# Opening of an attention stage: which of VectorE's early tasks comes first

## The edit

Three events of the plan change places: score 1 comes ahead of qr on VectorE; the row numbers move behind the exponentials of step 2; the second batch's statistics move from step 0 to step 2. No instruction is added or removed.

```diff
--- before.py
+++ after.py
@@ -101,7 +101,7 @@
     for i in range(1, TB):
         put(("delta", 0, i))
     at(0, ("job", "v", 0))
-    at(1, ("job", "k", 0, 1), ("kb", 0, 1))
+    at(1, ("ids", 0), ("job", "k", 0, 1), ("kb", 0, 1))
     at(2, ("job", "t1", 0, 1))
     at(3, ("job", "t2", 0, 1), ("q", 0, 1), ("xbo", 0))
     at(16, ("job", "wo", 0))
@@ -109,7 +109,7 @@
     for b in range(1, B):
         base = per * (b - 1)
         first = 3 if b == 1 else 0
-        at(base if b == 1 else base - 1, ("stats", b))
+        at(base + 2 if b == 1 else base - 1, ("stats", b))
         at(base + first, ("normz", b))
         at(base + first + 1, ("job", "zT", b))
         at(base + first + 2, ("job", "k", b, 0), ("kb", b, 0))
@@ -136,7 +136,7 @@
         at(base + 31, ("job", "logits", b))
         at(base + 32, ("job", "rank", b))
         at(base + 33, ("scatter", b))
-    plan += [("score", 0), ("exp", 0, 0), ("exp", 0, 1), ("qr", 0), ("ids", 0), ("score", 1)]
+    plan += [("score", 0), ("exp", 0, 0), ("exp", 0, 1), ("score", 1), ("qr", 0)]
     for s in range(STEPS + 2 * per + 2):
         if s < STEPS:
             plan.append(("turn", s, 0))
```

## The program it belongs to

```python
xn = (inputs - mu) / jnp.sqrt(var + 1e-05) * ln_gamma + ln_beta
xh = xn.reshape(b, s, H, Dh)
q = xh @ Wq + bq
k = xh @ Wk + bk
v = xh @ Wv + bv
p = pe @ Wp
content = jnp.einsum('bqhd,bkhd->bhqk', q + u_bias, k)
pos_score = _rel_shift(jnp.einsum('bqhd,khd->bhqk', q + v_bias, p))
attn = jax.nn.softmax((content + pos_score) / jnp.sqrt(jnp.float32(e)), axis=-1)
ctx = jnp.einsum('bhqk,bkhd->bqhd', attn, v).reshape(b, s, e)
return ctx @ Wo + bo
# then: x = _layernorm(x + attention), top-1 of 8 experts, layernorm,
#       a gated recurrence, layernorm, top-1 of 14 experts, layernorm
```

## Where the time went without the edit

| | before |
|---|---|
| median of 3 runs | 559.71 us (557.93 to 562.04) |
| the profiled execution | 559.33 us, span 557.5 us |
| TensorE matmuls busy, whole span | 454.2 us (81%) |
| VectorE, ScalarE, GpSimd busy | 357.0 (64%), 267.2 (48%), 248.6 us (45%) |
| TensorE busy from 28 to 240 us | 198.73 of 212 us, granted clock 1.00 |
| granted clock from 16 to 18, 18 to 20, 20 to 22, 22 to 24 us | 1.00, 0.69, 0.50, 0.96 |
| TensorE idle ahead of the first "turn" at 18.86 us | 1.01 us |
| ScalarE's copies of the first two turns | at 20.01 and 21.88 us, 0.60 us each |
| GpSimd: reciprocal root, delta, bias rows | from 25.96 to 27.24; 1.04; 1.27 us |

### Profiler output for the unedited kernel

One profiled execution on the slowest core, in us unless ns is written; L12 is line 12 of the kernel. 1 busy time (PEld: TensorE's weight loads), 2 busy tenths in 40 slices (PEclk: granted clock), 3 DMA queues, 4 the chain that ended last, 5 costly groups with the idle time before them and its releaser, 6 DMA issues. The chain is left out here.

```text
span 557.5 us, 9872 instructions
## 1 busy us (share of the span) xinstructions
PE 454.2 (81%) x3109; PEld 320.6 (58%) x3109; DVE 357.0 (64%) x893; ACT 267.2 (48%) x547; POOL 248.6 (45%) x260
## 2 busy tenths in 40 slices
PE   9898999999999999999656999269799795187760
PEld 7664565666756666666433999233366365076650
DVE  4976667677867687667344566377747685456662
ACT  2356567656576566767300555255443320054452
POOL 3452563466572763240213345343642655325560
PEclk9899999999999999999967999779889898588995
DMA  8599999999999000000211320460000000122205
GB/s 310 111 168 166 170 207 327 185 188 179 187 182 154 8 2 15 7 1 1 92 51 35 76 71 26 120 288 0 0 2 1 6 15 29 40 65 71 59 17 152
DMA packets 69395, 52.72 MB, mean 95 GB/s; under 512 B 3238, under 2 KB 67245, under 8 KB 68704
## 3 DMA queue, kind: packets, MB, share of 16 engines
q1 hardware_dynamic: 66656, 47.84, 44.0%
q0 software_dynamic: 2688, 4.25, 2.5%
HBM read 21.30 MB, written 32.09 MB: 96 GB/s over the span
## 5 line engine op out<-in xcount | busy, mean ns | idle before, releaser
L708 ACT ACTIVATE arena<-banks 128x512 f32<-128x512 f32 x128 | 76.4, 597 | 88.6 <-PE banks L921 88.4
L921 PE MATMUL banks<-ca,work 128*128 128x128 f32 x512 | 83.1, 285 | 17.7 <-ACT arena L708 13.8
L701 ACT ACTIVATE work<-banks,nmax 128x512 f32<-128x512 f32 x128 | 80.6, 685 | 12.1 <-DVE nmax L1321 11.9
L921 PEld LDWEIGHTS banks<-ca,work 128*128 128x128 f32 x512 | 54.2, 142 | 55.2 <-issue 43.4
L1321 DVE TENSOR_REDUCE nmax<-banks 128x2 f32<-128x1024 f32 x64 | 78.4, 1224 | 2.2
L903 PE MATMUL banks<-arena 32*128 32x512 f32 (+3 forms) x256 | 60.1, 435 | 0.0
L892 PEld LDWEIGHTS banks<-arena 32*128 32x128 f32 x256 | 41.3, 184 | 30.0 <-issue 23.2
L892 PE MATMUL banks<-arena 32*128 32x128 f32 x256 | 55.2, 295 | 0.2 <-DVE corr L1401 0.2
L1046 PE MATMUL banks<-t,arena 128*128 128x128 f32 x300 | 48.4, 301 | 6.3 <-DVE arena L1438 3.7
L1309 DVE COPY_PREDICATED banks<-ca,banks 128x256 f32<-128x256 uint32 x64 | 27.2, 426 | 38.9 <-PE banks L892 38.7
L1046 PEld LDWEIGHTS banks<-t,arena 128*128 128x128 f32 x300 | 41.8, 209 | 10.2 <-issue 6.2
(11 more groups left out here) (221 smaller groups left out, 829.3 us busy)
## 6 DMA issues: line engine op xcount, KB each, us to landing
regions<-zeros SPq DMA_DIRECT2D x15, 1040.0 KB
regions<-zeros SPq DMA_DIRECT2D x9, 1032.0 KB, 21.1
arena<-wp_in SPq DMA_DIRECT2D x1, 4624.0 KB, 26.3
arena<-wp_in SPq DMA_DIRECT2D x1, 4494.0 KB, 15.3
arena<-ct_in SPq DMA_DIRECT2D x2, 1024.0 KB, 9.0
arena<-regions SPq DMA_DIRECT2D x29, 65.0 KB
arena<-cb_in SPq DMA_DIRECT2D x1, 1660.0 KB, 8.5
arena<-regions SPq DMA_DIRECT2D x23, 64.5 KB
```

The source lines that it names most:

```text
L701: eng.activation(prob[:, r, :], bank[r], ACT.Exp, bias=nmax[:, s % 2, jj:jj + 1]).then_inc(s_exp, 1)
L708: eng.activation(probT[:, v % 2, j0 + jj, :, i % 2 * P:(i % 2 + 1) * P], PT.rearrange("p (t q) -> p t q", t=TB), ACT.Copy).then_inc(s_pTs, 1)
L921: mm = eng.transpose(PT[:, t * P:(t + 1) * P], prob[:, 2 * (s % 2) + jj, t * P:(t + 1) * P], ident)
```

## Timing with the edit

Change in run time: +0.38%.

The changed kernel took 562.27 us (median of 42 runs, 557.73 to 568.68), the kernel before 560.08 us (42 runs, 556.26 to 563.35). The ratio is 1.0038, 95% interval 1.0022 to 1.0054: slower by 2.1 us of 560.08, with 1.2 to 3.0 us as its interval. The direction and the range held (560.2 us, 558.2 to 562.8); the forecast slip of 0.5 us was a quarter of the measured one. The ratio leaves out the runs of the changed kernel that took over 566 us, which is 1.5% above its fastest; with all 42 of each kernel the medians differ by 2.2 us.

A forecast was written before the change was run, and what follows sets the result against it. TensorE was taken to set the pace between 18 and 45 us. Score 1 ahead gives 0, the late z costs 0.3 to 0.7 us: 559.7 + 0.5, about 560.2 us, between 558.2 and 562.8.

The forecast's parts named there:

- The mechanism: Second batch's chain: statistics end at 34.7 us, GpSimd's z at 41.5 instead of 35.5, transposition from 40.23 to about 41.6.
- The length of z: GpSimd, second batch: z taken at 3.1 us, behind reciprocal root 1.3, one delta 1.0 and bias rows 1.3 us.
- The wait's own cost: TensorE ahead of z's transposition: of 1.4 us, part absorbed by other waits, 0.3 to 0.7 us stays.
- The clock: Behind TensorE's new idle of 1.4 us the clock could fall, adding 2 us; it widens the upper side.
- Score 1 ahead: Score 1 ready at 20.3 instead of 23.5 us; TensorE turns step 1 behind score 2, so 0 us.
- The forecast's other side: Earlier exponentials close TensorE gaps through the first steps and late z finds slack: about 1 us less, 558.7.
- The zero writes: Row numbers start them 6 us later, a transfer that nobody waits for.

## Afterwards

### Why the prediction was right in direction and too small

The main cause of the slower time is the late z, the normalized rows of the second batch. Moving their statistics by two steps let TensorE run into an idle of 2.32 us ahead of z's transposition, behind which its granted clock stood at 0.50 for about 6 us. From step 4's last turn to step 6's last turn (a turn is the transposition of a step's exponentials) the kernel before took 9.04 us and the changed one 13.21 us, 4.2 us more. The statistics moved alone gave that stretch 13.26 us and a ratio to the kernel before of 1.0067 (1.0028 to 1.0107). The change with the statistics put back gave 9.05 us and 0.9998 (0.9967 to 1.0028). The change with z made ahead of one delta and the bias rows on GpSimd gave 9.04 us and 0.999 (0.9956 to 1.0024).

**The mechanism: right.** The forecast followed the chain from VectorE's statistics through GpSimd's reciprocal root, delta, bias rows and z to TensorE's transposition, and put the loss there. The trace shows that chain. Up to z each link came about 0.4 us ahead of its forecast (statistics done at 34.3 instead of 34.7 us, z started at 37.9 instead of 38.3), since TensorE was 0.5 us ahead there; z then took 1.0 us longer.

**The length of z: too short.** z was taken at 3.14 us, as in the kernel before, where it ran while VectorE worked on scores in PSUM. Moved to 37.9 us it ran beside VectorE's addition, scaling and combination of queries in SBUF and took 4.17 us; from z's start to the next GpSimd operation it was 4.13 us against 3.11 us. With the statistics back, z took 3.14 us again; when z was made ahead but still ran into those operations, 4.31 us. Its four equal operations tell more: the two beside VectorE's work in SBUF took 1.30 to 1.42 us each, the other two of the same execution 0.78 to 0.80 us, and it was the first two in the changed kernel and the last two with z made ahead. So z's length goes with its neighbour on VectorE, in all eight profiles; no run takes the neighbour away at z's late place. The other way round it does not hold for z: VectorE's addition took 0.97 us in the changed kernel against 0.69 us before, but there it started beside GpSimd's addition of the bias rows; beside z alone it took 0.69 us. The Trainium skill (GPSIMD Engine Reference, Key points) has GpSimd share its SBUF interfaces with VectorE, with contention for VectorE instructions with two SBUF inputs or in a two-port mode. The lengths of z agree: 0.78 to 0.80 us beside VectorE's work on PSUM, 1.30 to 1.42 us beside that on SBUF.

**The wait's own cost: too small.** 0.3 to 0.7 us was forecast for it, with z's transposition 1.4 us late. It came 2.0 us later on the span, and 2.5 us later counted from step 4's turn. With the wait filled by dummy matmuls, so that the clock stayed at 1.00, the late z cost 1.3 us. The share that later waits absorb was well judged: waits of 0.72 and 0.60 us before became none and 0.21 us with the dummy matmuls, 1.1 us in all. It was the lateness that was short, by the longer z and by TensorE's being 0.5 us ahead.

**The clock: the term that was mis-sized most.** The half clock behind the idle was held to be a risk on the upper side, of 2 us, and left out of the sum. It cost 2.9 us, the difference between 13.21 us and the 10.30 us with the dummy matmuls. All three profiles with the late z and no dummy matmuls show it. The forecast itself named the evidence, an idle of 1.01 us with the clock at 0.50 behind it in the profile before, and should have given the clock a share in the sum. How large a share, no run shows: behind idles of about 1.0 us the clock was low in 3 of 8 profiles, behind those of 2.3 us in 3 of 3, and none has an idle of 1.4 us.

**Score 1 ahead: wrongly put at 0 for all executions.** VectorE now dresses step 1's scores before it makes the rest of the queries. The forecast gave this nothing; the argument was that TensorE cannot turn step 1 sooner, because it turns it behind score 2. That was read from an execution whose clock had fallen to 0.50 at 20 us, which made TensorE slow enough for the exponentials to be there in time. In a second execution of the kernel before the clock stayed at 1.00 and TensorE waited 0.73 us for them. With score 1 ahead that wait is gone: 6.04 us instead of 6.83 us from the first turn to step 1's second turn, 0.8 us. The forecast's other side, that earlier exponentials close gaps and the late z finds slack, for a gain of about 1 us, was half right: the gain is there in the stretch, but the late z found no slack. The intervals of the totals are too wide to show 0.8 us. A further figure was off without harm: the rest of the queries was forecast for 23.2 us and came at 22.5, since two of its three operations took 0.56 and 0.42 us on VectorE, with GpSimd at rest, instead of 1.15 and 1.08 us beside GpSimd's deltas. Score 2 started at 22.85, so at 23.2 the queries would have held it up. The Trainium skill (TensorE: Matmul & The Clock Gate, "What's actually happening") has the clock at 1.2 or 2.4 GHz and says of the slow matmuls at a kernel's start that their number differs between runs of the same kernel: "it's run-variable". Behind an idle of about 1.0 us in this kernel's opening the traces differ in the same way: between 20 and 22 us the kernel before shows 0.50 and 1.00 in its two profiles, the changed one 1.00 and 0.56.

**The zero writes: right.** They started 5 us later (row numbers ready at 26.8 instead of 21.4 us), and with the statistics put back, which leaves them late, the kernel was level with the one before.

**The range held in part by luck.** The stretch from step 4's last turn to step 6's lost 4.2 us where 0.5 was forecast. 559.7 + 4.2 - 0.8 = 563.1 us is what this and the gain of score 1 would give, above the upper end of 562.8; the measured median was 562.27 us.

What stays open is the gap between the stretches and the totals. From the first turn to the last one of the attention the two profiles of the kernel before took 250.2 and 249.9 us, the two of the changed one 253.2 and 254.6 us, 3.0 to 4.7 us more. In all eight profiles, the edited kernels with them, the rest of that way is the same: 13.71 us from step 1's last turn to step 4's, and 220.2 to 220.3 us from step 6's last turn on. So nothing of the loss is given back up to about 270 us. The 42 runs show 1.2 to 3.0 us. Behind the attention the same work varies by more than the gap: from the first to the last transposition of tiles for the experts it is 232.3 and 228.9 us in two profiles of the kernel before and 229.6 and 233.7 us in two of the changed one. An execution of the changed kernel whose clock stayed up behind the late z would lose about 1.3 - 0.8 = 0.5 us, and a mixture of such executions with the others could give the measured time; but no profile shows one, so this is not shown.

### What to carry to other kernels

Before moving a small task of a side engine later, follow its whole chain to the engine that sets the pace, and price each link as it will run beside its new neighbours: equal GpSimd operations took 0.79 us beside VectorE's work in PSUM and 1.30 us and more beside its work in SBUF. An idle of the pacing matmul engine costs itself and the clock behind it; if the profile before has an idle of that size with a lower clock behind it, give the clock a share in the sum. A slack of zero read from one execution whose clock was low there is not a slack of zero: look for a profile of the same stretch at full clock.

### What the hardware showed that was not expected

- The clock's share of the loss was larger than the wait's: 2.9 us against 1.3 us, for a TensorE idle of 2.32 us.
- The idle of about 1.0 us ahead of the first turn was followed by the low clock in some executions (before, first profile: 0.50; change with z made ahead: 0.50; change, second profile: 0.56) and not in others (before, second profile; change, first profile; the statistics moved alone; the change with the statistics put back; the change with the wait filled by dummy matmuls: 1.00). A profile at the low clock can hide a wait: 0.73 us for the exponentials at full clock, none at half clock, in the same kernel.
- Four GpSimd operations of the same shape took 3.14 us in one place of the order and 4.17 to 4.31 us in another; the two beside VectorE's work in SBUF took 1.30 to 1.42 us each, the others 0.78 to 0.80.
